# The last cycle of a recommendation tower: products before layer 2, and the last output as one row

### What does this kernel compute?

```python
e = jnp.stack([tbl_f[ids[:, f]] for f in range(27)], axis=1)   # (2048, 27, 128), float32
inter = jnp.einsum('bnd,bmd->bnm', e, e)
i, j = jnp.triu_indices(27, k=1)
z = inter[:, i, j]                                              # 351 products a sample
h = jnp.concatenate([z, dense_ctx], axis=1)                     # + 16 dense inputs: 367
h = jnp.maximum(h @ W_top1 + b_top1, 0.0)                       # 512
h = jnp.maximum(h @ W_top2 + b_top2, 0.0)                       # 256
y = h @ W_top3                                                  # (2048, 1)
```

### Which lines change?

Three things in the last cycle. TensorE runs tile 0's products after two of the four layer 1 groups of the pair before, and the last turn and tile 1's products ahead of that pair's layer 2 (ScalarE's copies follow the same order; SyncE stores that pair's outputs later). ScalarE places the last pair's dense inputs behind its share of the product stores. The 128 outputs of the last tile, a column over 128 partitions, are turned into one row by a matmul with the identity, copied out of PSUM by ScalarE and stored as one row of 512 bytes, where 128 pieces of 4 bytes were stored before.

```diff
--- before.py
+++ after.py
@@ -208,6 +208,7 @@
         h1 = sb("h1", [P, M1, PAIR])
 
         y = sb("y", [P, 2, TILES])
+        last_row = dense[0:1, 0, 0:P]
 
         row_id_i = z[:, STEPS - 1, 0:ROWS_PER].bitcast(I32)
 
@@ -231,6 +232,7 @@
         mlp_ps = [bank(f"mlp_ps{i}") for i in range(2)]
         row_id = bank("row_id")
         spread_ps = mlp_ps
+        row_ps = emb_ps[0][0:1, 0:P]
 
         HALF_TABLE = part // GRAM_BANKS
 
@@ -268,6 +270,8 @@
         rows_placed = sem("rows_placed")
         biased = sem("biased")
         scored = sem("scored")
+        row_turned = sem("row_turned")
+        row_taken = sem("row_taken")
         y_stored = [sem(f"y_stored{i}") for i in range(2)]
 
         Z_LOADS = STEPS
@@ -395,9 +399,14 @@
 
             def store_tile_y(t):
 
-                sp.wait_ge(scored, LAST * TILES + t + 1)
                 first = LAST * PAIR + t * P
-                sp.dma_start(out[first:first + P, :], y[:, LAST % 2, t:t + 1]).then_inc(y_stored[LAST % 2], 16)
+                if t == TILES - 1:
+                    sp.wait_ge(row_taken, 1)
+                    sp.dma_start(out[first:first + P, :].rearrange("n o -> o n"), last_row
+                                 ).then_inc(y_stored[LAST % 2], 16)
+                else:
+                    sp.wait_ge(scored, LAST * TILES + t + 1)
+                    sp.dma_start(out[first:first + P, :], y[:, LAST % 2, t:t + 1]).then_inc(y_stored[LAST % 2], 16)
 
             sp.dma_start(idx[:, 0, :], ids_rows[0, :, :]).then_inc(idx_loaded[0], 16)
             sp.dma_start(first_ids_i, ids_onehot[:, 0:2 * PAIR]).then_inc(ids_first, 16)
@@ -431,9 +440,9 @@
                     store_y(p - 1)
             store_tile(0)
             load_tile_z(0)
-            store_y(LAST - 1)
             store_tile(1)
             load_tile_z(1)
+            store_y(LAST - 1)
             for t in range(TILES):
                 store_tile_y(t)
             for par in range(2):
@@ -621,9 +630,6 @@
                     if i + len(spread_ps) < NO:
 
                         spread_ids(i + len(spread_ps))
-                if p == LAST:
-
-                    gram_products(p, 0)
                 if p > 0:
                     if p == 1:
                         pe.wait_ge(weights_loaded, 2 * 16)
@@ -633,24 +639,28 @@
                     pe.wait_ge(z_loaded, p * Z_LOADS * 16)
                     for m in range(M1):
                         layer1(p - 1, 0, m, 0, PAIR)
-
-                        if p < LAST or m < TURN_BANKS - 1:
-                            turn(p, 1, m)
+                        turn(p, 1, m)
+                        if p == LAST and m == M1 // 2 - 1:
+
+                            gram_products(p, 0)
                 if p == 0:
                     spread_rows()
                 if p < LAST:
                     gram_products(p, 0)
-                if p > 0:
+                if 0 < p < LAST:
                     layer2(p - 1, 0, TILES)
-                if p == LAST:
-                    turn(p, 1, TURN_BANKS - 1)
                 gram_products(p, 1)
+            layer2(LAST - 1, 0, TILES)
             for t in range(TILES):
 
                 pe.wait_ge(last_z_loaded[t], Z_LOADS * 16)
                 for m in range(M1):
                     layer1(LAST, t, m, t * P, (t + 1) * P)
                 layer2(LAST, t, t + 1)
+
+            pe.wait_ge(scored, PAIRS * TILES)
+            nc.tensor.matmul(row_ps, y[:, LAST % 2, TILES - 1:TILES], ident[:], start=True, stop=True
+                             ).then_inc(row_turned, 1)
 
         @block.vector
         def _(dve):
@@ -824,16 +834,13 @@
                         show_table(i + 2)
                     if i + ahead < NO:
                         round_table(i + ahead)
-                if p == LAST:
-                    take_gram(p, 0)
                 chunk = (p - 1) * MLP_CHUNKS
                 if p > 0:
                     for m in range(M1):
                         take_layer1(chunk, m, 0, PAIR)
-                        if p < LAST or m < TURN_BANKS - 1:
-                            take_turned(p, 1, m)
-
-                place_dense(p)
+                        take_turned(p, 1, m)
+                        if p == LAST and m == M1 // 2 - 1:
+                            take_gram(p, 0)
                 if p == 0:
 
                     act.wait_ge(rows_spread, 1)
@@ -844,16 +851,19 @@
                     act.wait_ge(table_split, NO * GRAM_BANKS)
                 if p < LAST:
                     take_gram(p, 0)
-                if p == LAST:
-                    take_turned(p, 1, TURN_BANKS - 1)
+                    place_dense(p)
                 take_gram(p, 1)
 
             act.wait_ge(gram_taken, PAIRS * PAIR_GRAMS)
             for q in range(QUARTERS // 2, QUARTERS):
                 store_position(act, TILES - 1, q)
+            place_dense(LAST)
             for t in range(TILES):
                 for m in range(M1):
                     take_layer1(LAST * MLP_CHUNKS + t * LAST_CHUNKS, m, t * P, (t + 1) * P)
+
+            act.wait_ge(row_turned, 1)
+            nc.scalar.copy(last_row, row_ps).then_inc(row_taken, 1)
 
 
 # ---- launch: the inputs laid out, one core ----
```

### What did one profiled run look like?

How to read it: one execution, slowest core, us unless ns; L and a number is a source line. 1 busy time by engine, 2 the same in 40 slices (tenths; PEclk the granted TensorE clock), 3 DMA queues, 4 the chain that set the end, 5 groups by cost and what they waited for, 6 DMA issues and landing times.

```text
span 361.3 us, 8195 instructions
## 1 busy us (share of the span) xinstructions
PE 338.1 (94%) x3478; PEld 284.3 (79%) x3478; DVE 222.8 (62%) x160; ACT 178.1 (49%) x303; POOL 243.0 (67%) x263
## 2 busy tenths in 40 slices
PE   4999999999999999999999999999999999998860
PEld 1666779887888889888888888888888889987760
DVE  4999995899229942899049922999149903602011
ACT  4655885543644373534654364334473465553310
POOL 6777777777777777777777777777777777750000
PEclk9999999999999999999999999999999999999986
DMA  6956795864247934844247725775276625741300
GB/s 176 231 142 168 176 271 121 186 174 119 53 53 182 165 103 49 188 148 145 54 79 177 187 62 45 193 146 146 54 121 141 114 54 86 176 90 30 51 21 0
DMA packets 54122, 44.05 MB, mean 122 GB/s; under 512 B 39953, under 2 KB 44125, under 8 KB 54087
## 3 DMA queue, kind: packets, MB, share of 16 engines
q1 hardware_dynamic: 44135, 26.52, 33.8%
q0 software_dynamic: 8192, 16.79, 19.9%
q10 hardware_dynamic: 1760, 0.22, 0.4%
HBM read 36.43 MB, written 7.09 MB: 120 GB/s over the span
## 4 chain that ended last, share of the span: by engine, by line
PE 80%; ACT 5%; DMA 4%; issue 4%; DVE 3%; SPq 1%; ACTq 0%; DVEq 0%
PE emb_ps L537 21%; PE emb_ps L539 20%; PE gram_ps L565 12%; PE mlp_ps L582 11%; PE mlp_ps L591 8%; PE emb_ps L548 6%; DMA gram<-tbl_rows 3%; DVE table_lo L694 2%; ACT emb L774 1%; DMA last_products<-gram 1%; DVE onehot L678 1%; ACT h L800 1%; ACT gram L785 1%; DMA z<-last_products 1%; ACT emb L755 1%
## 5 line engine op out<-in xcount | busy, mean ns | idle before, releaser
L511 POOL DMA_INDIRECT rows<-tbl_rows,idx x256 | 242.2, 946 | 78.8 <-issue 73.5
L678 DVE TENSOR_TENSOR onehot<-ids_b,row_id 125x2048 fp32r<-125x2048 int32 x72 | 158.9, 2279 | 33.3 <-PE emb_ps L539 29.1
L537 PE MATMUL emb_ps<-onehot,table_hi 125*128 125x512 f32 (+1 forms) x400 | 148.2, 380 | 3.7 <-DVE table_lo L694 2.2
L539 PE MATMUL emb_ps<-onehot,table_lo 125*128 125x512 f32 (+1 forms) x400 | 143.3, 368 | 0.0
L537 PEld LDWEIGHTS emb_ps<-onehot,table_hi 125*128 125x128 f32 x400 | 76.3, 191 | 21.6 <-DVE table_lo L694 3.8
L539 PEld LDWEIGHTS emb_ps<-onehot,table_lo 125*128 125x128 f32 x400 | 76.4, 191 | 10.8
L706 DVE TENSOR_TENSOR mlp_ps<-mlp_ps,rows 128x256 f32<-128x256 f32 x16 | 6.9, 432 | 91.8 <-PE mlp_ps L591 91.8
L565 PEld LDWEIGHTS gram_ps<-emb 128*54 128x54 f32 x2048 | 53.4, 130 | 6.5 <-issue 3.0
L565 PE MATMUL gram_ps<-emb 128*54 128x54 f32 x2048 | 56.1, 214 | 2.2 <-ACT emb L755 0.8
L754 ACT COPY held<-emb_ps 128x256 f32<-128x256 f32 x38 | 14.2, 373 | 82.8 <-PE emb_ps L539 82.8
L785 ACT COPY gram<-gram_ps 118x432 f32<-118x432 f32 x64 | 33.1, 518 | 41.2 <-PE gram_ps L565 34.8
(11 more groups left out here) (23 smaller groups left out, 73.9 us busy)
## 6 DMA issues: line engine op xcount, KB each, us to landing
ids_b<-ids_onehot SPq DMA_DIRECT2D x33, 256.0 KB, 6.4
products<-gram SPq DMA_DIRECT2D x28, 216.0 KB
gram<-tbl_rows SPq DMA_DIRECT2D x9, 480.0 KB
rows<-tbl_rows,idx POOLq DMA_INDIRECT x256
z<-products SPq DMA_DIRECT2D x14, 126.0 KB
h<-tbl_rows SPq DMA_DIRECT2D x2, 480.0 KB
z<-products SPq DMA_DIRECT2D x7, 112.0 KB
w_sb<-w SPq DMA_DIRECT2D x1, 768.0 KB, 6.7
```

The costliest lines, as they stand in the source:

```text
L511: pool.indirect_dma_start(out=rows[:, t, f, :], out_offset=None, in_=gathered_tables[f], in_offset=bass.IndirectOffsetOnAxis(ap=idx[:, p, ...
L537: nc.tensor.matmul(ps[:, 0:width], table_hi[0:ROWS, k, j, :], columns[:, c, :], start=j == 0, stop=False)
L539: last = nc.tensor.matmul(ps[:, 0:width], table_lo[0:ROWS, k, j, :], columns[:, c, :], start=False, stop=j == ROWS_PER - 1)
L678: nc.vector.tensor_tensor(onehot[0:ROWS, seq % ONEHOT_RING, :].rearrange("p (j b) -> p j b", b=width), *operands, ALU.is_equal).then_inc(o ...
```

### What were the times without the change?

| what | value |
| --- | --- |
| median of three runs | 361.74 us |
| the profiled execution's own time | 363.08 us |
| its span in the trace | 361.3 us |
| TensorE (PE) busy | 338.1 us, 94% |
| VectorE (DVE) busy | 222.8 us, 62% |
| ScalarE (ACT) busy | 178.1 us, 49% |
| GpSimd (POOL) busy | 243.0 us, 67% |
| PE's share of the chain that ended last | 80% |
| mean granted TensorE clock | 0.988 |

### What did the forecast say?

In the last 45 us no engine is full and one dependency chain sets the end. Gains of 3.0 + 0.9 + 3.1 = 7.0 us, plus about 0.3, lead to 354.4 us, range 352.4 to 356.8.

### Did it help?

The edit saved 2.7% of the run time.

The changed kernel takes 352.39 us (352.07 to 352.69, 4 runs) against 361.72 us (361.22 to 362.67, 4 runs) for the kernel before: ratio 0.9727, 95% interval 0.9704 to 0.9751, 9.3 us faster. The prediction was 354.4 us with a range from 352.4 to 356.8; the direction was right, the size of the gain too small.

What follows compares the result with a forecast made beforehand.

Steps and rivals of the forecast that it cites:

- The step that the prediction mis-sized most: Last tile's output store: as one 512-byte row it lands in 3 us, where 128 four-byte pieces hold SyncE 6.8 us.
- The tail: From last score to end: the row's quicker landing, less the added turn and copy, gains net 3.1 us.
- turn and copy: After the last score: turning the output column and copying the row out, with their signals, costs about 0.7 us.
- The last z earlier: Last cycle: products ahead of layer 2 bring the last z about 4 us earlier; tile 1 begins 3.0 us earlier.
- The clock: Tile 1's layer 1: TensorE idles about 1 us before it instead of 2.6, so its 4.41 us shrink by about 0.9.
- The dense inputs: Last cycle, ScalarE: they move behind the stores and still end near 335, before TensorE wants them at 336; no gain counted.
- Layer 1 covering the copy ahead of tile 0's products: Before tile 0's products: layer 1 covers the wait for the last copy, gaining about 0.3 us.
- The feared losses: At the end and around the last turn or tile 0's z: fixed store cost and lateness give 362.5 us; slower 0.02.

### Why was the prediction right in direction and too small in size?

In what follows, z is the input of layer 1, laid out through DRAM; pair 6 is the pair before the last; tile 0 and tile 1 are the two halves of the last pair; and the score of a tile is the step on VectorE that makes its outputs.

**The main cause.** The largest part of the gain is the last output as one row. With the new order kept and the last tile's 128 outputs stored as a column again the kernel took 357.57 us, against 352.38 us with the row; with the row alone on the old order it took 357.6 us against 363.08 for the kernel before. SyncE's wait for the last store is 0.8 us with the row and 6.8 to 7.1 us with the column. The reason is the 128 writes of 4 bytes side by side in DRAM: the same 128 pieces from the same 128 partitions, but written 512 bytes apart to a scratch tensor, left a wait of 1.2 us (351.71 us in all, the last 128 outputs unwritten), and 128 pieces from one partition to adjacent places of the output left 5.9 us (357.25 us). Each of these two is one execution, and the first changed the tensor along with the distance. Second comes the new order of the last cycle, 4.0 us in the traces, third the place of the dense inputs in all the earlier cycles, 1.4 us.

The step that the prediction mis-sized most was this one. It said that the row would land in "3 us", "a bit under the 3.82 us of a much larger store", an estimate. That store moves 108 KB, with three others beside it; it was no measure for one row of 512 bytes, with which nothing else moves: from the last score to the end of the span the trace has two packets. The wait measured 0.8 us, 1.06 us with the issue. The tail (last score to end) shrank from 7.68 to 2.36 us, 5.3 us, where 3.1 was forecast. The other half of the term, turn and copy, was put at 0.7 us; from the score at 348.24 to the issue at 349.04 it is 0.80.

The Trainium skill, page DMA: Bandwidth & Descriptors, section Latency and other measured facts, says that a tiny transfer can't be quicker than a round trip to HBM of about 0.8 us. The 0.8 us of the row agree. The same page, section Specifications, has it that below 512 bytes the DMA engines read, modify and write. No trace here shows that step. The 4-byte pieces took 5.9 to 7.1 us side by side; 512 bytes apart the same size cost 0.4 us over the row, so the size by itself isn't what took long.

**The last z earlier: right, a little less kept than forecast.** The prediction had the last products 4.2 us earlier, of which about 3.0 would be left at tile 1, because the score of tile 0 would then free the bank late. Counted from the end of the last look-up (316.60 in the kernel before, 315.23 in the changed one, both in the traces), the last products began 16.41 us later before and 12.40 us now: 4.0 us. From there to tile 1 it took 12.83 us before (333.01 to 345.84) and 14.18 us now (327.63 to 341.81): 1.35 us given back, so 2.66 us kept where 3.0 were forecast, and the chain names the score. With layer 2 put ahead of the products again, and the dense inputs in their old place, TensorE waited 2.56 us for z and the kernel took 355.77 us, 3.4 over the changed one; in its trace 2.9 of these lie in the last cycle, clock included.

**The clock: right, a little more than forecast.** Forecast was 0.9 us off the 24 matmuls of tile 1; they went from 4.41 to 3.05 us, 1.36. The granted clock was 0.66 from 345 to 350 us after 2.60 us without work in the kernel before, and 1.00 after 1.14 us in the changed one. The Trainium skill, page TensorE: Matmul & The Clock Gate, section What's actually happening, says that the throttled state is the default and that activity lifts it; these rows agree. The dip in the clock doesn't seem to come in every execution: with only the row changed, two had a mean clock of 0.995 and spans of 356.4 and 356.6 us, two had 1.000 and 354.4 and 355.1. It may be part of why the kernel before scatters over 361.2 to 364.5 us and the changed one, whose mean clock was never under 0.999, only over 352.1 to 352.7. It isn't shown to be all of it: executions of the kernel before with one and the same mean clock, 0.990, took 361.85 to 364.04 us, and its mean also counts the end of the span, where TensorE has no work (0.56 from 355 to 361 us).

**The dense inputs: missed.** The prediction saw them move only in the last cycle ("behind the stores on ScalarE"), and so did the description of the change above it. The diff moves them in the other cycles too, from ahead of tile 0's product copies to behind them. With that alone undone the kernel took 354.08 us, 1.7 over the 352.38 of the changed one; in the traces the changed kernel's lead grows by 0.25 us a cycle to 1.37 us, and with the dense inputs put back it is gone (299.84 against 299.79 us at the same group). In the last cycle, where the prediction looked, putting them back alone left 352.26 us, no difference.

**Layer 1 covering the copy ahead of tile 0's products: 0.3 us forecast, not settled.** In the kernel before, TensorE waited 0.75 us between the look-ups and tile 0's products for a copy on ScalarE; the change puts layer 1 of pair 6 there. That wait went, but in the profiled execution layer 1 asks for pair 6's z sooner than it is there: TensorE waits 0.83 us for it, and nothing is gained. In a second profiled execution of the changed kernel layer 1 followed the look-ups without a wait, and the last products of the last pair began 28.82 us after those of pair 6 (298.59 to 327.41) instead of 29.21, 0.4 us sooner.

**The feared losses.** The prediction's case against itself was that the long wait at the end is the fixed cost of any small store, and that the last turn or tile 0's z comes late. The row took 0.8 us. TensorE waited 0.74 us for the copy of the last turn, as in the kernel before, and the only wait within tile 0's layer 1 was 0.47 us for the score of pair 6.

**The sum.** Forecast 3.0 + 0.9 + 3.1 + 0.3 = 7.3 us. In the traces the first two gave 2.66 + 1.36 = 4.0, the tail 5.3 and the covered copy nothing; the dense inputs in the early cycles, put at nothing, gave 1.4. That is 4.0 + 5.3 + 1.4 = 10.7 us. Where the changed kernel ran beside the one before again, the difference was 362.87 - 352.38 = 10.5 us, and the single parts undone cost 5.2 (row), 3.4 (layer 2's place) and 1.7 us (dense in the early cycles), 10.3 together. That this comes so near the whole is in part luck: the last turn ahead of layer 2, worth 1.2 to 1.3 us by the traces, was undone in none of the three. In the comparison that was forecast the kernel before did better than its profile, 361.72 us, and 9.3 remained. With the tail at its measured 5.3 us the forecast would have been 352.2 us, next to the 352.39 measured. That is luck too: it still leaves out the early cycles, and the kernel before ran 1.3 us faster there than in its profiled execution, from which the forecast took its times.

### What carries over to other kernels?

Look at the last wait of a program on its own: if SyncE waits microseconds for a store of a few hundred bytes while the DMA engines show nothing, look at how the store is cut. A column over the partitions that goes to adjacent words of DRAM is worth a turn on TensorE and a copy (0.8 us here) to make it one row, where it stands on the path to the end.

In the last cycle, what feeds a transfer goes ahead of work that feeds nothing but itself: the work then covers the transfer, and here TensorE no longer came out of a wait at a lower clock. After such a move read the chain again, as the next releaser is usually close: here the score of the tile before, 1.35 us of the 4.0.

When a diff moves a line out of one loop body into two places, check each place for all the cycles it runs in. Here one copy of ScalarE, 0.67 us long, cost 0.25 us in every cycle because it stood ahead of the copy that frees a bank.

### What did the runs show of the hardware?

A store of 128 pieces of 4 bytes to adjacent words of DRAM took 5.9 to 7.1 us from the end of its issue to its signal, whether the pieces came from 128 partitions (6.8 and 7.1) or from one (5.9), while its packets were moved within some tenths of a microsecond. With the pieces 512 bytes apart, in another tensor, it took 1.2 us, as one row 0.8. What exactly is shared by adjacent pieces (a line, a page or a channel of the memory) isn't told apart by these runs: only the distances of 4 and 512 bytes were tried, and only 128 pieces.

The issue itself differed by form too: 0.26 us for the row, 0.33 us for the column, 0.62 us for the row in pieces from one partition.

TensorE's granted clock from 345 to 350 us was 0.66 after 2.60 us without work in the kernel before, and 0.69 after 2.56 us with layer 2 put back; after 1.14 us without work it was 1.00. The 24 matmuls that follow took 4.41, 4.58 and 3.05 us.
